# Another common order for the late stages: self-attention of the second half ahead of the middle of the cross attention

**Trace summary.** The page is one execution under the profiler, slowest core; times in us unless marked ns, Lnnn a source line. Parts: engine busy times, 40 slices in busy tenths (PEclk is TensorE's granted clock), DMA queues, the critical chain, the costliest instruction groups (busy, mean ns, idle before and its releaser), DMA issues.

```text
span 713.4 us, 12911 instructions
## 1 busy us (share of the span) xinstructions
PE 636.6 (89%) x4686; PEld 446.7 (63%) x4686; DVE 469.8 (66%) x1003; ACT 427.8 (60%) x992; POOL 245.8 (34%) x203
## 2 busy tenths in 40 slices
PE   3988898888888899799999999999989969999994
PEld 2434555655567676655667687777656656777773
DVE  5979999999998698753477656564476852114113
ACT  2677989989896377322246476666578733433331
POOL 1048888888797243100011112111134530000000
PEclk9989999999999799989999999999989989999998
DMA  7032323323320190000000000000000000000000
GB/s 244 0 102 91 115 82 100 112 82 104 97 81 2 66 429 7 2 0 1 1 1 1 1 1 2 1 1 1 1 1 2 2 2 0 1 1 16 1 0 16
DMA packets 14641, 31.59 MB, mean 44 GB/s; under 512 B 2307, under 2 KB 5235, under 8 KB 13939
## 3 DMA queue, kind: packets, MB, share of 16 engines
q1 hardware_dynamic: 14579, 30.77, 12.9%
HBM read 29.98 MB, written 0.79 MB: 43 GB/s over the span
## 4 chain that ended last, share of the span: by engine, by line
PE 56%; DVE 14%; issue 13%; ACT 13%; POOL 3%; DMA 1%; POOLq 0%; DVEq 0%; SPq 0%; ACTq 0%
PE ps L1723 47%; ACT ps L1530 4%; ACT w_f L1541 3%; DVE arena L864 3%; PE ps L1817 3%; ACT arena L1530 2%; PE ps L1975 1%; PE ps L2248 1%; ACT arena L1541 1%; DVE ps L857 1%; PE ps L2128 1%; DVE w_f L813 1%; PE ps L2129 1%; DVE arena L1248 1%; POOL rstd L1322 1%
## 5 line engine op out<-in xcount | busy, mean ns | idle before, releaser
L1723 PEld LDWEIGHTS ps<-w_f,arena 128*128 128x128 f32 (+2 forms) x1064 | 109.9, 172 | 45.5 <-issue 36.1
L1723 PE MATMUL ps<-w_f,arena 128*128 128x128 f32 (+2 forms) x1064 | 117.6, 278 | 3.4 <-DVE arena L1260 1.5
L864 DVE TENSOR_TENSOR_SCAN arena<-ps,w_f 128x1024 f32<-128x1024 f32 x48 | 107.6, 2271 | 1.0 <-issue 0.7
L1579 ACT ACTIVATE arena<-ps 128x512 f32<-128x512 f32 (+4 forms) x140 | 66.5, 504 | 47.9 <-PE ps L1723 18.9
L1716 ACT ACTIVATE arena<-ps,cols 128x512 f32<-128x512 f32 x64 | 43.6, 686 | 64.3 <-PE ps L1723 64.3
L1817 PE MATMUL ps<-consts,arena 128*128 128x128 f32 x384 | 56.4, 278 | 25.5 <-ACT w_f L1541 14.6
L1723 PE MATMUL ps<-arena 77*32 77x128 f32 (+7 forms) x808 | 72.0, 345 | 2.5 <-ACT arena L1465 1.1
L1087 DVE SCALAR_TENSOR_TENSOR arena<-ps,arena 128x128 f32<-128x128 f32 x64 | 18.0, 344 | 81.1 <-PE ps L1723 81.1
L1817 PEld LDWEIGHTS ps<-consts,arena 128*128 128x128 f32 x384 | 42.6, 141 | 44.6 <-ACT w_f L1541 21.1
L1336 POOL TENSOR_TENSOR w_f<-arena,w_f 128x1024 f32<-128x1024 f32 x24 | 58.0, 2447 | 27.9 <-DVE arena L813 27.0
L1723 PE MATMUL ps<-x_kv_input_t,w_f 128*128 128x512 f32 x128 | 67.1, 609 | 0.3 <-DVE small L1272 0.3
(11 more groups left out here) (284 smaller groups left out, 1235.7 us busy)
## 6 DMA issues: line engine op xcount, KB each, us to landing
w_f<-b_c_rows SPq DMA_DIRECT2D x48, 256.0 KB, 3.2
w_f<-in_w_f SPq DMA_DIRECT2D x1, 4548.0 KB
arena<-b_c_rows SPq DMA_DIRECT2D x16, 256.0 KB, 3.6
w_f<-in_w_f SPq DMA_DIRECT2D x1, 3072.0 KB, 10.4
rows<-in_rows SPq DMA_DIRECT2D x1, 1216.0 KB, 9.5
w_m<-in_w_m SPq DMA_DIRECT2D x1, 1088.0 KB, 6.6
w_m<-in_w_x SPq DMA_DIRECT2D x1, 1024.0 KB, 13.4
residual<-in_x SPq DMA_DIRECT2D x1, 512.0 KB, 4.0
```

Of the source, the lines that this page charges most:

```text
L864: dve.tensor_tensor_scan(HB[n % RING].rearrange("p c n -> p (c n)")[:, way], decay[:, way], added[:, way], 0.0, ALU.mult, ALU.add).then_in ...
L1579: act.activation(dst, src, func, **k).then_inc(*L_["act"].did(step, n))
L1723: return pe.matmul(out_, lhs, rhs, start=start, stop=stop, **k)
```

**Starting point.**

| what | value |
|---|---|
| time, median of 3 | 713.81 us |
| profiled execution | 715.21 us, its span 713.4 us |
| TensorE busy | 636.6 us (89%) |
| TensorE weight load | 446.7 us (63%) |
| VectorE busy | 469.8 us (66%) |
| ScalarE busy | 427.8 us (60%) |
| GpSimd busy | 245.8 us (34%) |
| chain that ended last, by engine | PE 56%; DVE 14%; issue 13%; ACT 13% |

**Reference program.**

```python
# layer 0
x = x + mamba_forward(x) + mamba_backward(x)       # state-space scan, with a norm around it
x = x + cross_attention(layernorm(x), ctx)         # "x0": 16 heads, 77 keys, rotary positions
x = x + moe(x, experts=8, top_k=2, hidden=256)     # "f0": silu(x W1) * (x W2), then W3
# layer 1
x = x + self_attention(layernorm(x))               # "a1": scores scaled in bands of sigmoid(score)
x = x + perceiver_attention(layernorm(x), ctx)     # "x1": 8 heads of 64, keys from ctx and x, 205 in all
x = x + moe_block(x)                               # "g1": convolution, 16-head attention, norm, gate;
                                                   # "f1": 8 experts, hidden=512, ends the kernel
```

**Change tried.** Only the four tables of planned times change. They sort the same steps, with the same waits, into another order on TensorE, ScalarE, VectorE and GpSimd. In f0 the hidden and output products come in pairs of two and two, each second hidden product before its neighbour (`hg` 3 before 2), where before four hidden products were followed by four output products in the first half of f0. In a1 the batches 4 to 7 are placed at 108 to 153 instead of 114 to 185, so that they stand between the steps of the first half of x1 and end before the middle of it, and x1's batches 4 to 7 are left to follow alone until g1 begins. The planned time of the last gate step of g1 goes from 301.49 to 301.9. The diff, cut to the orders named:

```diff
 F0_TIMES = {
     "pe": {
-        "hg": (None, 0.32, 5.36, 7.08, 13.18, 14.9, 16.62, 18.34, 24.44, 26.16, 27.88, 29.6, 31.33, 35.23, 36.96,
-            40.87, 42.59, 46.5, 49.31, 52.13, 54.94, 58.73, 60.72, 65.6, 67.32, 72.02, 76.35, 78.89, 83.37, 89.77,
-            93.01, 95.87),
-        "y": (8.8, 9.9, 10.99, 12.08, 20.06, 21.16, 22.25, 23.34, 33.05, 34.14, 38.68, 39.77, 44.31, 45.4, 48.22,
-            51.03, 53.85, 56.81, 62.6, 64.51, 69.32, 70.56, 74.01, 75.11, 80.61, 81.98, 86.46, 88.68, 98.6, 100.11,
-            102.99, 104.08),
+        "hg": (None, 0, 8.68, 4.77, 14.31, 10.4, 19.94, 16.03, 25.57, 21.66, 31.2, 27.29, 36.83, 32.92, 42.46,
+            38.55, 48.09, 44.18, 57.73, 49.81, 61.08, 55.86, 67.43, 65.43, 71.76, 74.3, 78.64, 80.63, 85.11, 91.21,
+            96.93, 99.79),
+        "y": (6.49, 7.58, 12.12, 13.21, 17.75, 18.84, 23.38, 24.47, 29.01, 30.11, 34.64, 35.74, 40.27, 41.37, 45.9,
+            47, 53.4, 54.49, 62.8, 64.17, 69.43, 70.67, 76.03, 77.39, 82.63, 83.87, 87.66, 88.75, 93.78, 95.84,
+            102.37, 103.47),
     },
...
 A1_TIMES = {
     "pe": {
-        "xt": (56.66, 62.45, 76.2, 88.53, 114.52, 128.52, 139.1, 157.18),
-        "qkv": (57.91, 63.69, 78.07, 92.19, 119.63, 129.62, 142.39, 165.41),
-        "s": (60.45, 69.05, 81.71, 95.59, 122.37, 133.08, 148.09, 169.26),
-        "pt": (70.41, 83.07, 97.59, 123.34, 134.39, 149.18, 171.67, 176.58),
-        "o": (71.66, 86.19, 99.69, 125.43, 137.09, 150.43, 173.27, 180.22),
-        "out": (73.74, 87.56, 101.21, 127.55, 137.96, 152.35, 174.57, 183.53),
+        "xt": (51.86, 57.58, 70.52, 83.72, 108.62, 118.75, 129.38, 139.23),
+        "qkv": (52.58, 59.45, 73.48, 86.84, 109.46, 121.4, 130.56, 140.86),
+        "s": (55.59, 63.89, 77.12, 89.84, 113.58, 124.07, 134.46, 143.25),
+        "pt": (65.26, 78.49, 92.93, 114.42, 125.44, 135.76, 144.62, 149.4),
+        "o": (67.16, 80.36, 94.87, 116.08, 126.91, 136.73, 145.8, 151.06),
+        "out": (69.15, 82.35, 98.66, 117.39, 128.29, 137.87, 148.09, 152.2),
...
     "dve": {
-        "stats": (54.43, 54.71, 55.66, 55.94, 107.49, 107.21, 111.36, 111.64),
...
+        "stats": (49.75, 50.8, 50, 51.05, 106.51, 106.76, 107.56, 107.81),
...
 X1_TIMES = {
     "pe": {
...
-        "sc": (107.37, 112.51, 120.45, 125.7, 132.26, 139.25, 148.36, 154.09, 162.64, 168.3, 177.44, 182.71,
-            190.17, 195.37, 204.22, 209.84),
...
+        "sc": (106.37, 115.26, 123.25, 128.56, 135.91, 142.43, 150.24, 155.57, 162.78, 168.18, 179.03, 183.99,
+            192.31, 197.27, 205.59, 210.8),
...
 G1_TIMES = {
     "pe": {
-        "xt": (209.24, 231.34),
...
-        "sc": (222.16, 229.36, 234.86, 242.42, 253.55, 259.57, 268.77, 280.26),
...
-        "wo": (258.5, 260.95, 263, 274.16, 285.54, 287.01, 289.2, 293.87),
...
+        "xt": (211.62, 232.7),
...
+        "sc": (223.74, 230.72, 236.22, 243.78, 255.5, 260.55, 269.08, 279.81),
...
+        "wo": (263.21, 267.6, 273.27, 274.93, 286.91, 287.78, 289.26, 294.28),
...
```

More of the change, by code:

```diff
@@ L155 @@
+        "y": (6.49, 7.58, 12.12, 13.21, 17.75, 18.84, 23.38, 24.47, 29.01, 30.11, 34.64, 35.74, 40.27, 41.37, 45.9,
+            47, 53.4, 54.49, 62.8, 64.17, 69.43, 70.67, 76.03, 77.39, 82.63, 83.87, 87.66, 88.75, 93.78, 95.84,
+            102.37, 103.47),
     },
     "act": {
-        "silu": (0, 4.67, 7.31, 9.03, 15.12, 16.84, 18.57, 20.29, 26.38, 28.11, 29.83, 31.55, 33.27, 37.18, 38.9,
-            42.81, 44.53, 48.44, 51.26, 54.07, 56.89, 60.67, 62.67, 67.65, 69.53, 73.97, 78.3, 81.22, 85.32, 91.72,
-            95.15, 97.81),
+        "silu": (4.11, 1.95, 10.62, 6.71, 16.25, 12.34, 21.88, 17.98, 27.51, 23.61, 33.15, 29.24, 38.78, 34.87,
+            44.41, 40.5, 50.04, 46.13, 59.68, 53.26, 64.52, 62.75, 69.38, 67.38, 73.71, 76.25, 80.58, 82.58, 87.06,
+            93.16, 98.88, 101.74),
@@ L160 @@
     },
     "dve": {
[L162 to L166, removed]
+        "act": (4.76, 4.02, 11.28, 7.81, 16.91, 13.44, 22.54, 19.07, 28.17, 24.7, 33.8, 30.33, 39.43, 35.96, 45.06,
+            41.59, 52.51, 47.22, 60.33, 54.72, 66.38, 64.69, 70.11, 70.77, 75.65, 77.34, 81.34, 83.98, 89, 93.89,
+            100.92, 102.39),
@@ L167 @@
+        "acc": (8.9, 14.53, 20.16, 25.79, 31.42, 37.05, 42.69, 48.32, 55.81, 67.24, 71.99, 79.38, 85.19, 90.07,
+            97.17, 104.82),
     },
@@ L170 @@
     "pe": {
-        "xt": (56.66, 62.45, 76.2, 88.53, 114.52, 128.52, 139.1, 157.18),
-        "qkv": (57.91, 63.69, 78.07, 92.19, 119.63, 129.62, 142.39, 165.41),
[3 rows of a table removed]
-        "out": (73.74, 87.56, 101.21, 127.55, 137.96, 152.35, 174.57, 183.53),
+        "xt": (51.86, 57.58, 70.52, 83.72, 108.62, 118.75, 129.38, 139.23),
+        "qkv": (52.58, 59.45, 73.48, 86.84, 109.46, 121.4, 130.56, 140.86),
[3 rows of a table added]
+        "out": (69.15, 82.35, 98.66, 117.39, 128.29, 137.87, 148.09, 152.2),
     },
     "act": {
[7 rows of a table removed]
[7 rows of a table added]
     },
     "dve": {
-        "stats": (54.43, 54.71, 55.66, 55.94, 107.49, 107.21, 111.36, 111.64),
-        "mv": (54.99, 55.16, 56.58, 57.27, 110.66, 107.77, 111.92, 112.09),
-        "var": (55.34, 55.5, 57.11, 58.5, 111.2, 108.12, 113.32, 113.48),
[10 rows of a table removed]
-        "nmx": (64.66, 75.37, 87.52, 101.39, 125.89, 139.2, 154.58, 173.62),
-        "rz": (67.9, 77.88, 89.67, 103.54, 127.91, 140.33, 156.42, 176.23),
-        "y": (75.02, 88.05, 102.94, 128.07, 138.51, 152.85, 175.07, 184.92),
+        "stats": (49.75, 50.8, 50, 51.05, 106.51, 106.76, 107.56, 107.81),
+        "mv": (50.25, 51.3, 50.4, 51.91, 107.01, 107.15, 108.06, 108.66),
+        "var": (50.54, 51.78, 50.67, 52.38, 107.3, 107.43, 108.53, 109.14),
[10 rows of a table added]
+        "nmx": (60.06, 69.98, 82.75, 94.9, 118.23, 128.39, 140.43, 147.91),
+        "rz": (62.21, 73.34, 85, 97.04, 120.5, 130.16, 141.75, 149.04),
+        "y": (69.66, 82.88, 99.15, 117.91, 128.78, 138.62, 148.59, 153.08),
     },
     "pool": {
-        "rstd": (55.55, 56.12, 57.33, 58.71, 111.65, 108.34, 113.53, 114.1),
-        "res": (75.42, 88.46, 103.34, 128.47, 138.91, 153.25, 175.47, 185.32),
+        "rstd": (50.76, 51.99, 51.33, 52.6, 107.51, 108.08, 108.75, 109.35),
+        "res": (70.06, 83.28, 99.56, 118.31, 129.19, 139.02, 148.99, 153.48),
     },
@@ L211 @@
     "pe": {
[14 rows of a table removed]
-        "out": (121.27, 136, 149.33, 163.46, 178.26, 196.34, 205.9, 219.98),
[14 rows of a table added]
+        "out": (124.34, 138.14, 159.26, 169, 177.24, 193.99, 206.41, 221.55),
     },
     "act": {
[11 rows of a table removed]
[11 rows of a table added]
     },
     "dve": {
-        "stats": (76.22, 88.9, 103.79, 128.92, 140.05, 154.74, 175.92, 187.14),
-        "mv": (78.04, 89.24, 104.12, 129.25, 141.66, 155.08, 176.39, 188.48),
-        "var": (78.27, 89.47, 104.35, 129.48, 141.89, 156.58, 176.62, 188.71),
[12 rows of a table removed]
-        "res": (122.67, 137.87, 150.91, 164.85, 179.8, 197.65, 207.22, 221.29),
+        "stats": (71.43, 83.73, 100, 118.76, 130.29, 140.56, 149.44, 154.39),
+        "mv": (71.76, 84.64, 101.58, 119.1, 131.09, 140.9, 149.77, 154.72),
+        "var": (73.47, 84.87, 101.81, 119.33, 131.32, 141.87, 150, 154.95),
[12 rows of a table added]
+        "res": (126.7, 140.17, 160.58, 170.33, 178.55, 195.31, 207.75, 222.87),
     },
     "pool": {
-        "rstd": (78.48, 89.68, 104.57, 129.7, 142.1, 156.79, 176.83, 189.1),
[3 rows of a table removed]
+        "rstd": (73.68, 85.08, 102.02, 119.54, 131.53, 142.09, 150.22, 155.17),
[3 rows of a table added]
     },
@@ L267 @@
     "pe": {
[12 rows of a table removed]
-        "xat": (279.06, 297.43),
-        "gate": (281.63, 301.49),
[12 rows of a table added]
+        "xat": (281.79, 297.84),
+        "gate": (285.22, 301.9),
     },
     "act": {
-        "xt": (210.06, 236.37),
-        "yt": (214.5, 240.36),
-        "q": (218.2, 244.95),
-        "k": (220.09, 251.64),
-        "v": (222.39, 257.85),
-        "p": (227.51, 224.51, 229.59, 226.01, 235.17, 232.17, 235.77, 233.67, 239.76, 237.66, 243.15, 241.65,
-            248.34, 246.84, 248.94, 250.14, 258.45, 256.35, 260.55, 259.05, 265.33, 263.83, 269.61, 268.11, 273.19,
-            271.41, 276.49, 274.99, 284.18, 282.6, 286.37, 284.87),
@@ L292 @@
-        "pt": (228.99, 228.11, 231.57, 230.19, 237.06, 239.16, 241.05, 244.35, 243.75, 246.24, 245.64, 249.54,
-            252.33, 255.75, 261.15, 261.75, 262.63, 263.23, 266.91, 267.51, 270.21, 270.81, 273.79, 274.39, 277.09,
-            277.69, 279.28, 280.48, 286.97, 287.57, 288.45, 289.05),
-        "xat": (279.88, 300.84),
+        "xt": (212.44, 237.18),
+        "yt": (216.06, 241.6),
+        "q": (219.76, 246.24),
+        "k": (221.67, 253.23),
+        "v": (223.97, 262.45),
+        "p": (228.87, 226.09, 230.84, 227.48, 236.2, 233.42, 236.69, 234.81, 240.9, 239.02, 244.19, 242.8, 249.21,
+            247.33, 249.7, 251.35, 260.98, 258.2, 261.47, 259.59, 266.3, 263.93, 268.18, 266.79, 273.74, 271.43,
```

(25 more changed lines are left out.)

**Effect.** The edit cost 1.2% of the run time.

The kernel takes 723.13 us (median of 4 runs, 720.4 to 725.04) against 713.89 us for the kernel before on the same chip: 9.24 us more by the medians, a ratio of 1.0123 with a 95% interval of 1.0098 to 1.0148. It is slower. The forecast was 714.5 us, with 709 to 720 as its range.

The account below looks back on a forecast made before the run. The prediction held that the change could gain only the tensor engine's present waits and cost only waits it makes. Its terms, +1 + 0.8 - 1, gave about +0.8 us on 713.8; it predicted 714.5 us, range 709 to 720.

Parts of the forecast that it names:

- the change moves no work and can cost only the waits that it makes: Whole kernel: only the second half's order changes; gains limited to the tensor engine's present waits, costs to new waits.
- The expert layer as +0.8 us: First expert layer, a full 48.74 us stretch: occasional short stalls, estimated 0.05 us for each of 16 pairs, 0.8 us.
- the hand-over between its pairs: First expert layer: 1.45 us plus first hand-over between hidden product and use, about what one hidden product covers.
- The pairs as a nearly neutral order: First expert layer: products in pairs, one hidden product between a result and its use, costing 0.8 us in all.
- The move of self-attention 4 to 7 as about +1 us: Cross attention left alone: its stretch stays nearly full, about 1 us new idle time; nothing to win by the move.
- The tail of the gated attention as 0 to 1 us less: End of gated attention: second-norm chain, 3.5 us in two waits, keeps its dependences; 0, or 1 us less.
- The other side: Gated attention: early self-attention frees VectorE and ScalarE, the 3.5 us waits go, 709.5 us; faster by over 0.3%: 0.29.

**Why the prediction was right or wrong.**

The main cause of the 9.2 us, as far as the runs show it, is the start of the expert layer f0: the same work is put into an order in which TensorE waits there for ScalarE's table load, and then runs for 6 us at its lower clock. With the Silus and products of the layer's first two units exchanged alone in the old kernel, it took 4.5 us more (718.99 against 714.53 us). With them put back in the new kernel, 3.3 of the 9.2 us were gone. The other 5.9 us lie in several smaller waits behind it, and no run takes one of these out of the changed kernel by itself.

**That the change moves no work and can cost only the waits that it makes: right for the work, and half right for the cost.** There are 4686 matmuls in both profiles. In the profiled executions TensorE's idle time grew by 4.1 us, but its busy time for the same matmuls grew by 4.9 us. The sum had no term for the clock.

**The expert layer as +0.8 us, from 16 short stalls of 0.05 us: wrong, and this step failed most.** I took the layer as a stretch that starts full and priced the hand-over between its pairs. I didn't ask which unit comes first. The new order puts the second unit's Silu first, so ScalarE's table load of 1.28 us stands behind the wait for the newest products instead of running early. TensorE is idle for 2.82 us between 310 and 320 us instead of 0.75, and in the profile of the changed kernel its clock, already at 1.00, falls to 0.50 and stays there from 315 to 321 us. That start, which the sum had at nothing, is the 3.3 to 4.5 us above. The Trainium skill, "ScalarE: Activation LUTs", section "What ACT_TABLE_LOAD costs", gives about 1283 ns for the load itself; this trace agrees, with 1.28 us. The hand-over that I did price came out near its 0.8 us: between 320 and 400 us the changed kernel has two waits of TensorE for these products, 1.0 us in all, and not 16 of 0.05.

**The pairs as a nearly neutral order: not so by themselves.** Put into the old order of everything else, with the first unit first, they cost 11.2 us. The changed kernel as a whole shows no such loss: with pairs, exchanged start and move in the old surroundings the kernel took 20.0 us more, and with the new order of the other functions around them 9.2. That the other tables are fitted to the pairs is how I read it; their order was not run by itself.

**The move of self-attention 4 to 7 as about +1 us: the size wrong when it is made alone, and open in the changed kernel.** It rested on 0.45 us of idle time in 80 us of the old kernel (420 to 500 us). I read that as nothing to win, which held, and thought that a stretch so full would stay nearly so. With the move made alone in the old kernel, waits of 0.3 to 0.6 us raised the idle time of the same 80 us to 2.26 us, and the kernel took 4.3 us more (717.97 against 713.67 us). In the changed kernel, whose cross attention has a new order too, these 80 us have 1.41 us of idle time, 0.96 more than before, which is what was forecast; 1.26 of the 1.41 lie between 460 and 500 us, in the stretch of the cross attention left alone, as forecast. With everything behind the end of the expert layer put back into the old order, this move with it, the kernel still took 8.5 us more, so the 4.3 us can't simply be added here.

**The tail of the gated attention as 0 to 1 us less: right.** The lag falls from 9.7 us at the last result of the cross attention to 8.9 us at the last gate, and the wait for the second norms is 3.3 us from 3.5.

**The other side, a gated attention that flows without its waits:** it didn't happen; that wait stayed at 3.3 us.

The terms add up to 714.6 us, where the forecast says 714.5; that plays no part in the miss.

What stays open: with the start put back the changed kernel is still 5.9 us above the old one. Its profile shows 1.41 us more idle time between 320 and 400 us and 0.85 us more between 420 and 500 us; how the 5.9 us divide between the pairs, the hand-over to the cross attention, the move and the scatter of the executions was not settled. That parts add up was seen for one sum in the old surroundings (20.0 us), and not for the new order of the cross attention, which no run had alone.

**What to carry to other kernels.**

When engines with queues in order share one planned order, look first at the first step of each stage: what it waits for also holds back everything that is attached to it, such as a table load, and a gap there can cost clock as well. A stretch in which the busiest engine shows no idle time is no proof that its steps can be exchanged: moving one function's steps alone raised 0.45 us of idle time to 2.26. Orders of several functions may fit only together: the expert layer's table cost 11.2 us among the old orders of the others, where the whole set cost 9.2, so a set has to be tried whole and by halves before a part is blamed.

**What was not expected of the hardware.**

A short gap of TensorE can be followed by several us at the lower of its two clock levels (1.2 and 2.4 GHz). When only the first two Silus of the expert layer were exchanged in the old kernel, TensorE waited 3.4 us there, and the granted clock between 310 and 320 us was 0.83, from 1.00. In the changed kernel a wait of 2.82 us was followed by a clock of 0.50 from 315 to 321 us. The same start with the same wait, in a kernel that has the new order up to the end of the expert layer and the old one behind it, kept a clock of 1.00 between 310 and 320 us in its profiled execution. In a kernel with the old order up to the third score step of the cross attention and the new one behind it, the clock was 0.58 between 425 and 435 us, after several waits of at most 0.9 us and not one long one.

So the low stretch differs between executions whose orders are the same up to there, and it does so ahead of the layer too. At the start of the expert layer the kernel with the join at the third score step has the order of the old one, and its windows from 300 to 320 us show 0.51 and 0.97 (the figure after the busy times of the five engines), where the old kernel shows 0.66 and 1.00:

```profile
300.00:310.00 10.00, 7.67 (x21) 5.13 (x22) 4.72 (x26) 1.85 (x3) 0.55 (x1) 0.51 0.00 0
310.00:320.00 10.00, 10.00 (x47) 6.21 (x46) 5.09 (x15) 2.64 (x5) 0.00 (x0) 0.97 0.00 0
```

The Trainium skill, "TensorE: Matmul & The Clock Gate", section "What's actually happening", says that the number of slow matmuls at a kernel's start varies from run to run of the same kernel. These rows stand in the middle of a kernel and show a spread of the same kind. So a loss that goes through the clock is to be taken from several executions, and not from one trace.
